# Attention sink scores by DMA rows, grouped rank-4 matmuls, a reordered end, and the V bias moved into the eviction

## What was changed

- The sink scores are computed as rows: sink key stationary, q streaming, four groups of 32 PSUM rows. ScalarE copies them to SBUF, and two DMAs (SBUF to DRAM, DRAM to the columns of `M2`, 4 bytes per element) bring them into place. The first maximum waits for them, no longer the first scores matmul.
- The row of the 129th q column goes to the four row groups of `QR` by two DMAs in place of the selection matmuls and an eviction.
- `lora` writes its results in row groups 0 and 32, and the two `ct` matmuls of a step use one row group each.
- In the last tiles the FFN product of tiles 12 and 13 moves behind PV of tile 15; the last FFN tile ends in two parts of 256 columns, VectorE takes it in quarters, and the last normalisation is shared by ScalarE and VectorE, each half stored from a queue of its own. The second moment is signalled before the negated mean.
- The V bias is added by VectorE in the eviction of V. GpSimd no longer adds it to the residual tiles, and the sink value is used as it is. The bias tile is loaded in two halves among the early loads. The small key loads come later on GpSimd's queue, and the first four evictions of V behind four casts of x.

```diff
-    k0m_d = nc.dram_tensor("k0m", [128, 1], F32, kind="ExternalInput")
-    k0e_d = nc.dram_tensor("k0e", [2, 1], F32, kind="ExternalInput")
+    k0m_d = nc.dram_tensor("k0m", [128, 32], F32, kind="ExternalInput")
+    k0e_d = nc.dram_tensor("k0e", [128, 32], F32, kind="ExternalInput")
...
+    qrow_d = nc.dram_tensor("qrow", [4, 512], BF16, kind="Internal")
+    sink_d = nc.dram_tensor("sink", [4, 512], F32, kind="Internal")
...
+            sy.dma_start(BVB[:, 0:512], bvb_d[:, 0:512]).then_inc(q_bvb, 16)
             for p in range(4):
                 sy.wait_ge(a_xp, p + 1)
                 load_wv(4 + p, p)
+            sy.dma_start(BVB[:, 512:1024], bvb_d[:, 512:1024]).then_inc(q_bvb2, 16)
...
-            sy.dma_start(SEL[:, :], sel_d[:, :]).then_inc(q_sel, 16)
             sy.dma_start(V0B[:, :], v0b_d[:, :]).then_inc(q_v0b, 16)
-            sy.dma_start(BVB[:, :], bvb_d[:, :]).then_inc(q_bvb, 16)
             sy.dma_start(BB[:, :], bb_d[:, :]).then_inc(q_bb, 16)
...
+            sy.wait_ge(a_e2, 1)
+            sy.dma_start(qrow_d[:, :], KE[1:128:32, :]).then_inc(q_qrow, 16)
+            sy.wait_ge(q_qrow, 16)
+            sy.dma_start(QR[0:128:32, :],
+                         qrow_d.rearrange("(o n) s -> o (n s)", o=1).broadcast_to([4, S])
+                         ).then_inc(q_qr, 16)
+
+            sy.wait_ge(a_sk, 1)
+            sy.dma_start(sink_d[:, :], SK[0:128:32, :]).then_inc(q_srow, 16)
+            sy.wait_ge(q_srow, 16)
+            sy.dma_start(M2[:, :].rearrange("p (j k) -> p j k", k=2)[:, :, 1],
+                         sink_d.rearrange("n (j p) -> p (n j)", p=128),
+                         allow_slow_non_contiguous=True).then_inc(q_sk, 16)
...
+            for k in range(NT - 4, NT - 1):
                 store(k)
+
+            sy.wait_ge(a_out, NT)
+            sy.dma_start(out_d[(NT - 1) * 128:NT * 128, 0:512],
+                         RING[NS - 1][:, 0:512]).then_inc(q_out[NS - 1], 16)
...
-            def spread_q():
+            def sinks():
                 te.wait_ge(a_e2, 1)
-                te.wait_ge(q_sel, 16)
+                te.wait_ge(a_qk, 8)
+                te.wait_ge(q_k0, 32)
                 for n in range(4):
-                    ins = te.matmul(bank(n), SEL[:, n * 128:(n + 1) * 128], KE[:, :],
-                                    start=True, stop=True)
-                ins.then_inc(t_qr, 1)
-
-            def sinks():
-                te.wait_ge(a_lora, 1)
-                te.wait_ge(q_k0, 32)
-                for j in range(NT):
-                    te.matmul(PB[:, j:j + 1], QT[:, j * 128:(j + 1) * 128],
-                              K0M[:, :], start=True, stop=False)
-                    ins = te.matmul(PB[:, j:j + 1], QR[0:2, j * 128:(j + 1) * 128],
-                                    K0E[0:2, :], start=False, stop=True)
+                    te.matmul(PB[32 * n:32 * n + 32, 512:1024], K0M[:, :],
+                              QT[:, n * 512:(n + 1) * 512], start=True, stop=False,
+                              tile_position=(0, 32 * n))
+                for n in range(4):
+                    ins = te.matmul(PB[32 * n:32 * n + 32, 512:1024], K0E[32 * n:32 * n + 2, :],
+                                    KE[32 * n:32 * n + 2, :], start=False, stop=True,
+                                    tile_position=(32 * n, 32 * n))
                 ins.then_inc(t_sink, 1)
 
             def lora():
-                te.wait_ge(a_qr, 1)
+                te.wait_ge(a_sk, 1)
                 te.wait_ge(q_lora, 64)
+                for h in range(2):
+                    for n in range(2):
+                        te.matmul(PB[32 * n:32 * n + 32, h * 512:(h + 1) * 512], LDB[0:100, :],
+                                  DAB[0:100, h * 512:(h + 1) * 512], start=True, stop=True,
+                                  tile_position=(0, 32 * n))
                 for n in range(2):
-                    te.matmul(PB[0:4, n * 512:(n + 1) * 512], LDB[0:100, :],
-                              DAB[0:100, n * 512:(n + 1) * 512], start=True, stop=True)
-                for n in range(2):
-                    ins = te.matmul(PB[0:4, (2 + n) * 512:(3 + n) * 512], LUB[0:50, :],
-                                    UAB[0:50, n * 512:(n + 1) * 512], start=True, stop=True)
+                    ins = te.matmul(PB[32 * n:32 * n + 32, 1024:1536], LUB[0:50, :],
+                                    UAB[0:50, n * 512:(n + 1) * 512], start=True, stop=True,
+                                    tile_position=(0, 32 * n))
                 ins.then_inc(t_lora, 1)
 
             def scores(j):
                 if j == 0:
-                    te.wait_ge(v_sink, 1)
+                    te.wait_ge(a_lora, 1)
+                    te.wait_ge(q_qr, 16)
                 else:
                     te.wait_ge(a_exp, j)
                 for n in range(4):
                     te.matmul(bank(n), QT[:, j * 128:(j + 1) * 128],
                               KT[:, n * 512:(n + 1) * 512], start=True, stop=False)
                 for n in range(4):
-                    ins = te.matmul(bank(n), QR[32 * n:32 * n + 2, j * 128:(j + 1) * 128],
-                                    KE[32 * n:32 * n + 2, :], start=False, stop=True,
+                    ins = te.matmul(bank(n), QR[32 * n:32 * n + 1, j * 128:(j + 1) * 128],
+                                    KE[32 * n:32 * n + 1, :], start=False, stop=True,
                                     tile_position=(32 * n, 0))
                 ins.then_inc(t_s, 1)
 
                 else:
                     te.wait_ge(v_weff, c)
                 for n in range(2):
-                    ins = te.matmul(bank(6 + n), AB[0:4, c * 128:(c + 1) * 128],
-                                    UB[0:4, n * 512:(n + 1) * 512], start=True, stop=True)
+                    ins = te.matmul(bank(6 + n), AB[32 * n:32 * n + 4, c * 128:(c + 1) * 128],
+                                    UB[32 * n:32 * n + 4, :], start=True, stop=True,
+                                    tile_position=(32 * n, 0))
                 ins.then_inc(t_ct, 1)
...
+            def ffn_end():
+                i = NT - 1
+                te.wait_ge(v_y, 2 * i + 1)
+                for q, dst in ((2, bank(7)[:, 0:256]), (3, bank(4)[:, 0:256])):
+                    if q == 2:
+                        te.wait_ge(v_z, 2 * (i - 1) + 2)
+                    for c in range(ND):
+                        ins = te.matmul(dst, X1T[i % 4][:, c * 128:(c + 1) * 128],
+                                        WEFF[:, c * D + q * 256:c * D + (q + 1) * 256],
+                                        start=(c == 0), stop=(c == ND - 1))
+                    ins.then_inc(t_ffn, 1)
...
-            spread_q()
+            sinks()
             vunit(21)
             vunit(22)
             lora()
             vunit(23)
             vunit(24)
-            sinks()
             vunit(25)
             ct(0)
             scores(0)
                 pv(i, 1)
                 if i < 2:
                     ct(5 + 2 * i)
-                else:
+                elif i < NT - 2:
                     ffn(i - 2, 0)
                     ffn(i - 2, 1)
-            for i in range(NT - 2, NT):
+            for i in range(NT - 4, NT - 1):
                 ffn(i, 0)
                 ffn(i, 1)
+            ffn(NT - 1, 0)
+            ffn_end()
...
             def vevac(u):
                 t, n = VU[u]
                 ve.wait_ge(t_v, u + 1)
-                ve.tensor_copy(VH[:, t * D + n * 512:t * D + (n + 1) * 512],
-                               bank(VBANK[u])).then_inc(v_v, 1)
+                if u == 0:
+                    ve.wait_ge(q_bvb, 16)
+                if u == 8:
+                    ve.wait_ge(q_bvb2, 16)
+                ve.tensor_tensor(VH[:, t * D + n * 512:t * D + (n + 1) * 512],
+                                 bank(VBANK[u]), BVB[:, n * 512:(n + 1) * 512],
+                                 OP.add).then_inc(v_v, 1)
 
             def smax(j):
                 ve.wait_ge(t_s, j + 1)
+                if j == 0:
+                    ve.wait_ge(q_sk, 16)
                 ve.reduce_max(M2[:, 2 * j:2 * j + 1], bank(0, 4), axis=AX)
                 ve.drain()
                 ve.tensor_reduce(NM[:, j:j + 1], M2[:, 2 * j:2 * j + 2], axis=AX, op=OP.max,
...
+            def z_end():
+                i = NT - 1
+                ve.wait_ge(g_yb, i + 1)
+                for q in range(4):
+                    sl = slice(q * 256, (q + 1) * 256)
+                    src = (bank(6)[:, 0:256], bank(6)[:, 256:512], bank(7)[:, 0:256],
+                           bank(4)[:, 0:256])[q]
+                    ve.wait_ge(t_ffn, 2 * i + max(q, 1))
+                    ve.tensor_tensor(RING[i % NS][:, sl], RING[i % NS][:, sl], src, OP.add)
+                    ve.drain()
+                    ve.bn_stats(ST[:, 12 + 6 * q:18 + 6 * q], RING[i % NS][:, sl])
+                ve.drain()
+                ve.bn_aggr(MV2[:, 2 * i:2 * i + 2], ST[:, 12:36]).then_inc(v_ag2, 1)
+                ve.drain()
```

(174 more changed lines are left out.)

## What the kernel has to compute

```python
# per batch element: x [2048, 1024]
q = x @ w_q.T + b_q            # 129 columns: 128 + 1
k = x @ w_k.T + b_k
v = x @ w_v.T + b_v
k_full = concat([k_0, k]); v_full = concat([v_0, v])     # one sink key and value
out = softmax(q @ k_full.T) @ v_full
x = layernorm(x + x + out)
W_eff = W + up_aux @ (lora_up @ (lora_down @ down_aux))  # rank 4
x = layernorm(x + x @ W_eff.T + b)
```

## Where the time went without the edit

| what | value |
|---|---|
| time, median of 3 runs | 301.0 us (300.11 to 301.01) |
| profiled execution, its own time | 301.38 us |
| its span, slowest core (core 0) | 299.7 us |
| spans of cores 0 to 7 | 299.7, 297.4, 293.0, 293.6, 296.4, 296.0, 294.0, 293.1 us |
| mean granted TensorE clock of cores 0 to 7 | 0.972, 0.972, 0.989, 0.983, 0.977, 0.983, 0.989, 0.994 |
| TensorE busy, share of the span | 283.5 us, 95% |
| VectorE, ScalarE, GpSimd busy | 183.7, 127.0, 167.8 us |
| share of TensorE in the chain that ended last | 88% |
| idle of TensorE before the FFN matmuls (line 394), released by the x1 transposition | 1.2 us |
| granted clock, core 0, 78 to 95 us | 0.70 |
| granted clock, core 2, 78 to 95 us | 1.00 |
| cast of V from PSUM (line 473), mean of 32 | 687 ns |
| add of a PSUM operand to a ring tile (line 520), mean of 32 | 685 ns |

### One profiled run, no edit

One profiled execution on the slowest core, in us unless ns is written; L12 is line 12 of the kernel. 1 busy time (PEld: TensorE's weight loads), 2 busy tenths in 40 slices (PEclk: granted clock), 3 DMA queues, 4 the chain that ended last, 5 costly groups with the idle time before them and its releaser, 6 DMA issues.

```text
span 299.7 us, 4359 instructions; the slowest of 8 cores (293.0 to 299.7 us)
## 1 busy us (share of the span) xinstructions
PE 283.5 (95%) x1334; PEld 121.7 (41%) x1334; DVE 183.7 (61%) x311; ACT 127.0 (42%) x204; POOL 167.8 (56%) x108
## 2 busy tenths in 40 slices
PE   7489999999999999999999999999999999999980
PEld 2134444444623333344444444444444444444430
DVE  0036326113237878878868778778778688656672
ACT  3121662322202223437347356455464473454363
POOL 2000001993002542999897796797887977978240
PEclk9979999999958999999999999999999999999997
DMA  5999997999802323463483684764756734622233
GB/s 150 296 343 336 317 345 267 142 156 297 304 0 57 49 52 74 90 101 110 86 214 104 159 195 97 203 185 97 210 131 152 210 107 87 158 70 65 78 105 142
DMA packets 61158, 47.51 MB, mean 159 GB/s; under 512 B 51898, under 2 KB 52026, under 8 KB 61136
## 3 DMA queue, kind: packets, MB, share of 16 engines
q1 hardware_dynamic: 58240, 40.64, 50.9%
q0 software_dynamic: 2896, 6.60, 9.8%
HBM read 28.67 MB, written 8.39 MB: 124 GB/s over the span
## 4 chain that ended last, share of the span: by engine, by line
PE 88%; DMA 5%; DVE 3%; ACT 1%; issue 1%; SPq 0%; ACTq 0%; DVEq 0%
PE PB L381 37%; PE PB L262 18%; PE PB L394 16%; PE PB L357 5%; DMA stg<-wvP 4%; PE PB L253 2%; PE PB L255 2%; PE PB L360 2%; PE PB L372 1%; DMA x1t<-x1b 1%; DVE M L478 1%; PE PB L237 1%; PE PB L315 1%; PE PB L336 1%; PE PB L334 1%
## 5 line engine op out<-in xcount | busy, mean ns | idle before, releaser
L381 PE MATMUL PB<-VH,pt 128*128 128x512 bf16 x512 | 113.6, 379 | 0.0
L381 PEld LDWEIGHTS PB<-VH,pt 128*128 128x128 bf16 x512 | 48.8, 98 | 60.6 <-issue 4.0
L262 PE MATMUL PB<-WV,XT 128*128 128x512 bf16 x256 | 62.3, 399 | 5.4 <-DVE WV L457 5.4
L394 PE MATMUL PB<-WEFF,x1t 128*128 128x512 bf16 x256 | 57.7, 379 | 1.2 <-DMA x1t<-x1b 1.2
L473 DVE CAST VH<-PB 128x512 bf16<-128x512 f32 x32 | 21.2, 687 | 41.1 <-PE PB L262 41.1
L623 ACT ACTIVATE p<-PB,NM 128x2048 bf16<-128x2048 f32 x16 | 31.5, 1967 | 31.7 <-DVE NM L480 31.7
L262 PEld LDWEIGHTS PB<-WV,XT 128*128 128x128 bf16 x256 | 25.1, 101 | 39.7 <-issue 13.8
L723 POOL TENSOR_TENSOR ring<-ring,BVB 128x1024 f32<-128x1024 f32 x16 | 37.7, 2356 | 5.6 <-DMA ring<-x 5.6
L740 POOL TENSOR_SCALAR ring<-ring,R,NM 128x1024 f32<-128x1024 f32 x16 | 19.2, 1199 | 36.6 <-ACT x1b L644 36.6
L735 POOL TENSOR_TENSOR ring<-ring,VT 128x1024 f32<-128x1024 f32 x16 | 37.7, 2356 | 3.3 <-POOL VT L731 3.3
L743 POOL TENSOR_TENSOR ring<-ring,BB 128x1024 f32<-128x1024 f32 x16 | 37.7, 2358 | 2.4
(11 more groups left out here) (68 smaller groups left out, 203.8 us busy)
## 6 DMA issues: line engine op xcount, KB each, us to landing
stg<-xP SPq DMA_DIRECT2D x16, 512.0 KB, 16.9
out<-ring SPq DMA_DIRECT2D x15, 512.0 KB, 2.9
stg<-wvP SPq DMA_DIRECT2D x8, 512.0 KB, 13.9
ring<-x POOLq DMA_DIRECT2D x8, 512.0 KB, 18.8
ring<-x SPq DMA_DIRECT2D x8, 512.0 KB, 4.2
WEFF<-WT POOLq DMA_DIRECT2D x8, 256.0 KB, 9.9
WQS<-wqkP SPq DMA_DIRECT2D x2, 576.0 KB, 15.4
V0B<-v0b SPq DMA_DIRECT2D x1, 512.0 KB, 16.9
```

The lines of the kernel that those rows point to most:

```text
L262: return te.matmul(bank(VBANK[u]), XT[:, c * S + t * 128:c * S + (t + 1) * 128], WV[:, c * D + n * 512:c * D + (n + 1) * 512], start=(c == ...
L381: ins = te.matmul(bank(4 + n), PT[i % 4][:, c * 128:(c + 1) * 128], VH[:, c * D + n * 512:c * D + (n + 1) * 512], start=(c == 0), stop=(c ...
L394: ins = te.matmul(bank(6 + n), X1T[i % 4][:, c * 128:(c + 1) * 128], WEFF[:, c * D + n * 512:c * D + (n + 1) * 512], start=(c == 0), stop= ...
```

## Expected

TensorE was taken to bound the kernel where the change acts; 6.3 (matmuls) + 4.5 (clock) + 2.4 (end) = 13.2 us, less about 1.2 us for the new DMA chain, gave 289.0 us, range 285.5 to 294.5.

## On the chip

The edit saved 1.3% of the run time.

| | before | after |
|---|---|---|
| time, median | 300.56 us | 296.64 us |
| ratio to before | | 0.987 (95% interval 0.983 to 0.990) |
| spans of cores 0 to 7 | 299.7, 297.4, 293.0, 293.6, 296.4, 296.0, 294.0, 293.1 us | 294.6, 294.4, 291.1, 294.0, 293.7, 291.4, 292.0, 293.5 us |
| first q matmul, mean of the cores | 43.6 us | 42.3 us |
| from there to the first PV matmul, mean | 57.8 us | 59.4 us |

The last three rows are worked out from the timelines of TensorE on all eight cores. Some executions run slower on half of the chip whatever the kernel (one of four of the changed kernel took 311.2 us, one of four with the bulk loads held 329.2 us), and ratios go by the others. The change is faster by 3.9 us (1.3%), a third of what was forecast. The stretch that should have given most of it, between the first q matmul and the first PV matmul, became 1.6 us longer.

A forecast was written before the change was run, and what follows sets the result against it.

The forecast's parts named there:

- The removed matmuls: Before and around the attention loop: sink matmuls save 2.9 us, selection matmuls 0.9, ct 2.1, lora 0.4; together 6.3 us.
- The clock: Stretch up to 92 us: half clock vanishes with the sparse sink matmuls, saving about 4.5 us on the slowest core.
- The DMA chain of the sink scores: Before the first maximum: row leaves at about 72 us, two 4.7 us hops end near 82, costing about 1.2 us.
- the queues are full until 81 us: Remark on the sink scores' DMA chain: its hops end near 82 us, and the queues are full until 81 us.
- Its way to the other side: Sink scores' element DMA lands near 97 us, TensorE idles 12 us, its clock falls: 303 us; slower given 0.04.
- The end: Last tiles: FFN tiles covering the x1 transposition save 1.2 us, the last tile's changes another 1.2; together 2.4 us.
- quarters, shared normalisation and earlier signal: Last FFN tile: quarters, earlier signal of the moment and halves on two engines instead of two ScalarE passes save 1.2 us.
- The V bias: Eviction of V costs 685 instead of 687 ns and GpSimd was off the path, so it gives nothing.

## Review

### Why the prediction was wrong: two landings took the place of the removed work

The main cause: the change took the work out of TensorE's queue nearly as forecast, but made it wait for two small DMA landings, the sink scores and the inputs of the LoRA factors, while bulk loads filled the DMA engines; and on each core the longer of the two waits (2.6 to 5.3 us) was followed by a stretch at half clock (0.50, 1.2 GHz). With the sink DMAs replaced by a constant and the LoRA loads issued first the kernel took 288.8 us, ratio 0.960; the change as made took 296.6 us, ratio 0.987. The forecast was 289.0 us. The missing 7.6 us are these two waits and the clock behind them: between the first q matmul and the first PV matmul they cost 59.4 - 51.4 = 8.0 us on the mean core, 5.4 of it idle and the rest, by the granted clock, at half clock. That 288.8 us lies so near the forecast is in part luck: that kernel leaves out the landing for which 1.2 us had been charged, and the removed matmuls and the end gave nearly 2 us less than their terms.

Point by point:

- **The removed matmuls.** Forecast: 2.9 us for the sinks, 0.9 for the selection matmuls, 0.4 for lora, 2.1 for ct. Right in kind, a little large: the sinks went from 3.4 to 0.65 us (2.7), the selection matmuls of 0.86 us are gone, lora went from 1.05 to 0.86 us (0.2), and a step of ct from 0.53 to 0.32 us (8 x 0.21 = 1.7). Together 5.5 us instead of 6.3.
- **The clock.** Forecast: the fall to half clock vanishes with the sparse sink matmuls, 4.5 us on the slowest core. Size and cause of the old fall were right: from the first q matmul to the first PV matmul core 0 took 60.1 us before and core 2, which kept its clock, 55.7; and with only those matmuls taken out of the kernel before, seven of eight cores kept 1.00, where six had fallen, and it took 295.0 us. The step failed in taking the gain as kept: the sum had no term for a fall behind a new wait. In the changed kernel TensorE idled 5.3 us on core 0 and then ran at 0.50 from 90 to 95 us; on core 3 it idled 4.2 us and ran at 0.50 from 75 to 80. Not every short wait did this: core 1 waited 1.9 us for the LoRA loads and kept 1.00 up to 85 us, while a core of the kernel before without its sink matmuls waited 1.6 us and fell to 0.67; what decides between them stays open. The Trainium skill (TensorE: Matmul & The Clock Gate, What's actually happening) says that half rate is the default and activity releases it; these traces agree, for with no one-column matmuls and no wait above 0.6 us all eight cores stayed at 1.00 from 60 to 105 us.
- **The DMA chain of the sink scores.** Forecast: leaves at 72 us, two hops of 4.7 us as for a transposition of P, lands at 82, costs 1.2 us. This is the step that failed: the hops were priced too low. On core 0 the row left at 70.5 us, 2 us after it was ready, because SyncE first waited for the hop of the 129th q row. Then the hops took 6.2 and 9.2 us, and the scores landed at 86.0 us. The first maximum, the eviction behind it and TensorE waited, 5.3 us, and the clock did the rest. The price of 4.7 us came from transpositions that ran when the queues were empty; this chain ran while 4 MB of residual tiles were loaded. With those loads held until the scores had landed, the last hop took 2.9 to 5.3 us and the kernel 293.2 us, ratio 0.973. The prediction had the sentence that the queues are full until 81 us, and did not put it into the sum. Its way to the other side, the scores landing near 97 us with an idle TensorE and a fallen clock, had the mechanism right and the landing 11 us too late. The Trainium skill (DMA: Bandwidth & Descriptors, Queues, rings and completion order) has each DMA engine go round between its queues packet by packet. The measurement fits that, a hop that gets slower when another queue is full, though no run here shows the arbitration itself.
- **The LoRA loads.** Not in the prediction at all. Before they landed almost unseen, at 71.5 us on core 0, with lora starting at 74.4, and only core 7 waited, 0.4 us. TensorE reaches lora 28.8 us after its first q matmul in both kernels, so the change itself does not bring it there sooner; that core 0 arrived 3.1 us earlier is its earlier start. The change makes the loads later: the last of them is issued at 58.5 us on the mean core instead of 55.9, of which 1.3 us are the two key loads put ahead of them on the same queue and the rest a later begin of that queue. They landed at 72.2 us on core 0 and TensorE waited, 4.2 us on core 3. Removing only the sink DMAs therefore gave little, 294.6 us: core 0 spanned 286.3 us but core 7, which waited 3.8 us for these loads, 293.2 us.
- **The end.** Forecast: 2.4 us. The gap before the last FFN tile closed, but the new order and last tile gave 1.2 us: with the old end put back (all but the earlier signal of the second moment), PV start to the end of the span grew from 191.4 to 192.6 us. The forecast took 1.2 us for quarters, shared normalisation and earlier signal, and did not see that VectorE, with four tiles to finish behind the last PV, is busy without a break for 16 us. On core 0 it has the last second moment 2.4 us behind the end of TensorE, where it took 1.9 us before.
- **The V bias.** Forecast: nothing. Right: the eviction takes 685 ns instead of 687, GpSimd's busy time fell from 167.8 to 125.5 us, and no wait of TensorE on GpSimd existed before or after.
- **The start.** Not in the prediction. Core 0 reached its first q matmul 3.1 us earlier, the mean core 1.3 us. With the key loads put back in front the kernel took 296.0 us and the mean start was 42.9 us; the means of all six traces with this start lie between 42.3 and 43.9 us, those of the two with the old one are 43.6. A gain on the mean core is therefore not shown. One difference is: with the old start the clock fell between 10 and 20 us on five of eight cores in both traces (core 0 before, 0.83, behind a wait of 5.1 us for a weight cast), with the new start on none of 48. Which part of the change does this was not tried; the order of the first evictions and the bias halves were not tried alone.

### What to carry to other kernels

Moving a small result from an engine to a DMA chain trades busy time for latency: price each hop from a hop that ran under the same load of the queues, count the hops, and ask what must wait for the last one. When loads are put behind others on a queue, or the engine that needs them gets faster, list every load whose slack is less than the shift; each becomes a wait, and here the waits of 2.6 us and more on TensorE in the changed kernel were paid again at half clock. Such loads are cheapest to fix by their place in the queue: with the sink scores off the path, issuing four small loads ahead of eight large ones took the kernel from 294.6 to 288.8 us. The best time with the whole computation in place is 293.2 us, with the bulk loads held; that together with the small loads first was not run.

### What the runs showed of the hardware

- A DMA of 2048 elements of 4 bytes took 2.9 to 5.3 us with the bulk loads held back and 6.5 to 10.0 us beside them. In the kernel after, the queue that SyncE issues on moved 2088 packets with 0.04 MB between 64 and 86 us, next to 5.19 MB on the other queue:

```profile
q0 software_dynamic: 1948, 5.19, 86.2%
q1 hardware_dynamic: 2088, 0.04, 6.3%
```

- The last of the four LoRA loads landed, in the kernel after, 12.5 to 15.2 us after its issue behind eight loads of 256 KB on its queue, and 3.9 to 5.3 us after its issue where it was put ahead of them.
- TensorE's clock fell in two ways: behind an idle stretch (5.3 us on core 0 after the change), and without any idle time, in or right behind 3.4 us of one-column matmuls that the profile counts as 100% busy (0.64 from 80 to 85 us and 0.50 from 85 to 90 us on core 0 before the change). With those matmuls removed the second kind was gone.
